# Value sums of the first attention in half lumps of 256 columns, spread over the steps

### What is the reference?

```python
Q = jnp.einsum('bsd,hkd->bhsk', x, WQ)
K = jnp.einsum('bsd,hkd->bhsk', x, WK)
V = jnp.einsum('bsd,hkd->bhsk', x, WV)
scores = jnp.einsum('bhqd,bhkd->bhqk', Q, K) / math.sqrt(d_k)
scores = jnp.where(causal, scores, -jnp.inf)
probs = jax.nn.softmax(scores, axis=-1)
attn = jnp.einsum('bhqk,bhkv->bhqv', probs, V)
return jnp.einsum('bhsv,hdv->bsd', attn, WO)
```

### What does the change do?

Each lump's value sums are cut at column 256 of the lump into two parts. For the first two groups one part is placed in nearly every step, for the third group the parts are spread in the same way over its steps, and the last group keeps its places with both parts together. The lump's semaphore is raised after its second part. The flag that starts a PSUM bank afresh is set only for the first matmul of a bank.

```diff
+        def value_parts(h):
+            first, left = [], CH // 2
+            rest = []
+            for kt, qc, q, c, m in half_segments(h):
+                n = min(m, left)
+                if n > 0:
+                    first.append((kt, qc, q, c, n))
+                if m > n:
+                    rest.append((kt, qc, q + n, c + n, m - n))
+                left -= n
+            return first, rest
...
-                at_ = 2 * NH * g_ + (NH + 2 + h_ if g_ == GROUPS - 1 else 12 + 3 * h_ // 2 if g_ == GROUPS - 2
-                                     else max(13, 12 + 2 * h_))
-                VALUES.setdefault(min(at_, ITEMS), []).append((g_, h_))
+                if g_ == GROUPS - 1:
+                    VALUES.setdefault(min(at_, ITEMS), []).append((g_, h_, (0, 1)))
+                    continue
+                for part_ in (0, 1):
+                    i_ = 2 * h_ + part_
+                    at_ = 2 * NH * g_ + (12 + 3 * i_ // 4 if g_ == GROUPS - 2 else max(12 + min(i_, 1), 11 + i_))
+                    VALUES.setdefault(at_, []).append((g_, h_, (part_,)))
...
-            def values(g, h):
+            def values(g, h, parts=(0, 1)):
...
-                for kt, qc, q, c, w_ in half_segments(h):
+                for kt, qc, q, c, w_ in [seg for part in parts for seg in value_parts(h)[part]]:
                     for j in range(HG):
                         m = nc.tensor.matmul(bank[6 + qc][32 * j:32 * j + 32, q:q + w_],
                                              v0[:, kt, HG * g + j, :], probs_of(g, j // 2, h)[:, j % 2, c:c + w_],
-                                             start=kt == 0, stop=h == NH - 1, skip_group_check=True)
-                m.then_inc(n.pv, 1)
+                                             start=kt == 0 and q == 0, stop=h == NH - 1, skip_group_check=True)
+                if 1 in parts:
+                    m.then_inc(n.pv, 1)
...
-                for g, h in VALUES.get(v, ()):
-                    values(g, h)
+                for g, h, parts in VALUES.get(v, ()):
+                    values(g, h, parts)
```

More of the change, by code:

```diff
@@ L1020, in attn0_tensor @@
                         subtract(*PROJECT[k - 2])
-                for g, h in VALUES.get(v, ()):
-                    values(g, h)
+                for g, h, parts in VALUES.get(v, ()):
+                    values(g, h, parts)
                 if piece_at(v) is not None:
                     tokens(piece_at(v))
-            for g, h in VALUES[ITEMS]:
+            for g, h, _ in VALUES[ITEMS]:
                 if h == NH - 1:
```

### What does the profiler show before the change?

One profiled execution on the slowest core, in us unless ns is written; L12 is line 12 of the kernel. 1 busy time (PEld: TensorE's weight loads), 2 busy tenths in 40 slices (PEclk: granted clock), 3 DMA queues, 4 the chain that ended last, 5 costly groups with the idle time before them and its releaser, 6 DMA issues.

```text
span 558.4 us, 10892 instructions; the slowest of 8 cores (542.4 to 558.4 us)
## 1 busy us (share of the span) xinstructions
PE 498.4 (89%) x4289; PEld 315.7 (57%) x4289; DVE 360.4 (65%) x978; ACT 324.2 (58%) x463; POOL 185.5 (33%) x235
## 2 busy tenths in 40 slices
PE   7999999987768788798889998999999977799986
PEld 4677776853222323232357776778587634467755
DVE  5966867576977787851178679631831777777553
ACT  3777687514475665647539877763253045848724
POOL 5655547200012222212103424359440127245400
PEclk9899999999995999967999999999977876878877
DMA  7622323110000000000000211000130022211000
GB/s 162 213 89 78 104 74 114 38 39 2 1 0 1 1 1 1 2 1 1 2 1 0 71 35 48 2 11 1 33 73 0 1 56 58 54 35 30 2 1 9
DMA packets 12244, 20.24 MB, mean 36 GB/s; under 512 B 3225, under 2 KB 6690, under 8 KB 12066
## 3 DMA queue, kind: packets, MB, share of 16 engines
q1 hardware_dynamic: 12194, 19.55, 12.6%
HBM read 12.04 MB, written 4.33 MB: 29 GB/s over the span
## 4 chain that ended last, share of the span: by engine, by line
PE 70%; DVE 15%; ACT 9%; issue 3%; DMA 1%; SPq 1%; ACTq 0%; DVEq 0%
PE psum L536 16%; PE psum L295 9%; PE psum L296 8%; PE psum L297 8%; PE psum L961 7%; ACT arena L1069 4%; PE psum L916 3%; PE psum L941 2%; DVE mx L1134 2%; DVE x L612 2%; DVE mx L1892 2%; PE psum L344 2%; PE psum L1613 1%; PE psum L1585 1%; PE psum L672 1%
## 5 line engine op out<-in xcount | busy, mean ns | idle before, releaser
L576 ACT ACTIVATE arena<-psum,b 128x1024 f32<-128x1024 f32 (+1 forms) x80 | 82.9, 1041 | 34.3 <-PE psum L297 33.8
L1134 DVE TENSOR_REDUCE mx<-psum 128x8 f32<-128x1024 f32 x72 | 85.5, 1219 | 23.5 <-PE psum L941 18.3
L1069 ACT ACTIVATE arena<-psum 128x1024 f32<-128x1024 f32 x72 | 71.5, 1025 | 36.9 <-PE psum L916 36.6
L454 POOL TENSOR_TENSOR arena<-arena 128x512 f16<-128x512 f32 x48 | 54.8, 1162 | 100.3 <-ACT arena L463 100.3
L536 PE MATMUL psum<-ws,arena 128*128 128x128 f32 x640 | 79.2, 278 | 4.0 <-DVE x L612 4.0
L536 PEld LDWEIGHTS psum<-ws,arena 128*128 128x128 f32 x640 | 76.2, 192 | 8.8 <-issue 5.9
L1111 POOL TENSOR_SCALAR_AFFINE_SELECT arena<-arena 128x256 f32<-128x256 f32 x64 | 26.0, 406 | 146.5 <-ACT arena L1069 146.5
L612 DVE SCALAR_TENSOR_TENSOR x<-psum,gw,x 128x128 f32<-128x128 f32 x144 | 39.1, 341 | 31.3 <-PE psum L536 25.9
L295 PE MATMUL psum<-uH,ws 128*128 128x512 f16 x128 | 49.2, 384 | 0.2 <-ACT arena L576 0.2
L296 PE MATMUL psum<-uH,ws 128*128 128x512 f16 x128 | 49.2, 385 | 0.0
L297 PE MATMUL psum<-uL,ws 128*128 128x512 f16 x128 | 49.0, 383 | 0.0
(11 more groups left out here) (314 smaller groups left out, 1119.4 us busy)
## 6 DMA issues: line engine op xcount, KB each, us to landing
kept<-ws SPq DMA_DIRECT2D x8, 512.0 KB, 3.5
ws<-kept SPq DMA_DIRECT2D x8, 512.0 KB, 3.6
arena<-arena SPq DMA_DIRECT2D x24, 128.0 KB, 2.3
arena<-in_W SPq DMA_DIRECT2D x6, 384.0 KB, 6.1
arena<-in_PJ SPq DMA_DIRECT2D x2, 512.0 KB, 6.4
ws<-in_W SPq DMA_DIRECT2D x6, 128.0 KB, 6.1
x<-in_x SPq DMA_DIRECT2D x2, 256.0 KB, 3.8
arena<-in_W SPq DMA_DIRECT2D x2, 256.0 KB, 4.8
```

What stands on the lines that cost most here:

```text
L454: nc.gpsimd.tensor_tensor(fL[:, i % 2, r], fh[:, n % HB, r], fH[:, i % 2, r], ALU.subtract).then_inc(f.lo, 1)
L576: nc.scalar.activation(dst, pre, func, bias=bias).then_inc(f.act, 1)
L1069: nc.scalar.activation(probs_of(g, hp, h).rearrange("p j n -> p (j n)"), slot0("s", v), ACT.Exp, scale=float(DH0) ** -0.5).then_inc(n.exp, 1)
L1134: nc.vector.reduce_max(mx0[:, b % 2, :, at:at + 3 * step + 1:step], o_.rearrange("p (j s n) -> p j s n", j=2, n=P), AX_X).then_inc(n.mxd, 1)
```

### What were the times without the change?

| | us |
|---|---|
| median of three runs | 553.93 (553.3 to 555.79) |
| profiled execution, its own time | 560.16 |
| its span, slowest core (core 7) | 558.4, mean granted clock 0.906 |
| its span, core 6 | 556.5, clock 0.910 |
| its span, core 2 (shortest) | 542.4, clock 0.958 |
| TensorE busy, core 7 | 498.4 (89%) |
| VectorE / ScalarE / GpSimd busy, core 7 | 360.4 / 324.2 / 185.5 |
| value sums, core 7 | 177.4 to 275.4 in the span, 480 records |

### What did the forecast say?

In the first two groups a chain of waits, no full engine, was taken as the bound: 17 pairs at 0.28 us give 4.8 us, less 0.6 for slow-clock stretches, so 549.7 us, range 546.3 to 553.8.

### Faster or slower?

Change in run time: -1.2%.

| | before | after |
|---|---|---|
| median of six runs each, us | 554.86 | 549.04 |
| ratio of the runs | 1 | 0.9876 (0.9829 to 0.9922) |
| span of the slowest core in the profile, us | 558.4 | 545.9 |
| first to last exponential of the first attention, mean of eight cores, us | 115.5 | 110.7 |

The kernel is 1.2% faster, 6.9 us by the ratio, 4.3 to 9.5 by its interval; the medians differ by 5.8. In some executions, whatever the kernel, the cores of one die run at a lower granted clock and the time is some per cent longer, as in one of the six after (574.14 us): medians are of all runs, ratios and compared spans leave such runs out. The single profiled execution of before was a long one for its kernel, so its span is not the measure; the first attention is 4.8 us shorter in the mean of the eight cores.

A forecast was written before the change was run, and what follows sets the result against it.

The forecast's parts named there:

- The step that was to bring the gain: First two groups: half a lump in every step gives TensorE 1.23 us against the exponential's 1.03, closing the maxima tile's wait.
- its 0.28 us: First two groups: predicted saving for each pair of steps, from 2.83 us to an estimated 2.55.
- the parts' price: Value sums: 352 matmuls instead of 240 over the same columns, priced at nothing.
- the engines' sums of work: Two steps of the first two groups, once the wait closes: 2.46 us by TensorE, 2.44 by VectorE plus its row work.
- VectorE's 2.55: First two groups: estimated time of two steps after the change, from VectorE's 2.44 us plus its row work.
- TensorE's sum: First two groups: TensorE's work of 0.39 + 0.50 + 0.34 us in each step, 2.46 for two.
- 17 pairs of steps at 0.28 us: First two groups: the total predicted gain, 4.8 us, with 7.1 us of waits ahead of maxima tiles leaving room.
- the wait at this copy: Where a group's sums are copied: TensorE's longest wait for the exponential, 1.3 us, was to stay.
- the third group was said to gain nothing: Third group of the first attention: no gain predicted there, nor in the last group.
- 0.6 us were taken off for stretches at 1.2 GHz: First two groups: at that clock TensorE is full and gains nothing; 0.6 us deducted because some cores have such stretches.
- The two counts of exponentials: Evidence for the clock deduction: in 20 us core 7 did 11 at mean clock 0.74, core 2 did 13 at 1.00.

### Why was the prediction right, and where its steps were off?

The prediction was 549.7 us, 4.2 us less than before; 549.04 was measured, and by the ratio of the runs the gain is 6.9 us (4.3 to 9.5). The direction and the place were right. The step that was to bring the gain had the wrong reason, the gain of single pairs of steps was spread far wider than its 0.28 us, and the parts' price and the third group were not nothing.

**The main cause.** With a lump nearly every second step, two plain steps of the first two groups (one unmasked maxima tile in each, no transposes of a finished group's sums) were bound by a chain of maxima tile (0.39 us), value lump (1.00), score (0.34), exponential (1.03) and gaps. There are two such chains, one over the even and one over the odd steps, and the one with the lump in it sets the pace. Halving the lump takes 0.43 us out of that chain and puts the other half into the other chain, which has room for it. The pace followed the larger part one for one: with whole lumps of 1.00 us on the chain two plain steps took 2.89, with the lump cut at 384 columns, so that the steps carried 384 and 128 in turn, 2.68 with a part of 0.79 us, and with halves of 0.57 us 2.46. With the lump cut but both parts left together they took 2.78 to 2.90 as before (2.78 where the shorter row transpose, 0.28 us, stands in the maxima tile's place). At the full clock the second group took 28.8 us before, 27.2 with the uneven cut, and 26.2 with halves in the first two groups alone. The first group's best core took 27.9 before and 25.3 with halves in the first two groups alone. That is 5.2 us in the two groups.

**The wait that was to close.** The prediction said that the maxima tile after a step without a lump waits for the exponential, because that step has too little work of TensorE's to hide it, and that half a lump there closes the wait, so that the engines' sums of work set the pace (2.46 us for TensorE and an estimate of 2.55 with VectorE's row work). This step failed in its reason, although the chain that the prediction set out from already had the lump in it. Idle matmuls of 256 columns put into the empty steps, with the lumps left whole, filled the wait and gained nothing: 28.8 us for the second group as before, with TensorE busy 26.7 us of it instead of 23.2, and 0.9979 of the time (0.9938 to 1.002). Work in the empty step is not what pays; the lump's way out of the other chain is. VectorE's 2.55 did not bind: two plain steps took 2.46, with VectorE busy about 2.0 of them. TensorE's sum came nearer: after the change it is busy 2.38 us of the 2.46, so the chain (0.39 + 0.57 + 0.34 + 1.03 us and 0.13 of gaps) and TensorE's own work are now almost equally long, and that the predicted 2.46 equals the chain's is a coincidence of numbers. Around the masked steps after (core 7, 196.4 to 198.6) TensorE's own work alone is the chain.

TensorE's program order is what makes the lump part of the chain: its operands are ready long before (the last exponential needed by the lump that starts at 190.18 on core 7 before was done at 178.25), but it stands behind the maxima tile that waits, and the next score stands behind it. The Trainium skill, "TensorE: Matmul & The Clock Gate", section "The mechanism", says that matmuls start and end strictly in program order; the trace agrees, for in the kernel before the lump starts at 190.18, the moment the maxima tile of 189.79 is through.

**The sum.** The prediction added 17 pairs of steps at 0.28 us to 4.8 us, against 5.2 measured at the full clock, and that the two are close is partly luck. Of the nine pairs of the second group only three are plain; they gained 0.43, 0.32 and 0.43 us, 1.2 of the group's 2.6. Two others gained 0.29 and 0.41, the masked ones 0.03 and 0.11. The pair at the end of the group, where the sums are copied out, gained 0.83, and the pair that opens the group lost 0.30. The prediction said that the wait at this copy stays. It did not: TensorE's wait there fell from 1.3 to 0.9 us, and the copy began 1.08 us behind the exponential of the step with the last part, where it had begun 1.91 us behind; about 0.4 of that is the half lump that stands ahead of it in place of a whole one.

**The price of the parts, and the third group.** The additional matmuls were priced at nothing, and the third group was said to gain nothing. The cut as such is free: with both parts together a lump took 1.00 us as before. But each part that stands alone took 0.57 us instead of 0.50. In the third group, where TensorE's waits came to 2.4 us in 19.5 before, this cost: its stretch went from 19.5 to 20.1 us and the busy time of its sums from 9.62 to 10.49; with that group's lumps put back together it took 19.5 again, and 9.66 on the sums.

**The clock.** 0.6 us were taken off for stretches at 1.2 GHz. The two counts of exponentials beside it, 11 and 13 in 20 us, each hold one copy of the sums: they are 10 and 12. In the one profiled execution of each kernel the cores' time at 1.2 GHz in the first attention was 31.6 us in the mean before and 28.2 after. With the lumps cut but left together it was 28.2 as well, and there the first attention took 114.6 us, where the change took 110.7: so the clock is not where the gain comes from.

**The balance.** 5.2 us less the third group's 0.6 is 4.6, and the first attention was 4.8 us shorter in the mean of eight cores (115.5 to 110.7). By groups this agrees less well, because the stretches at 1.2 GHz lay elsewhere: the first group was 4.3 us shorter (its time at 1.2 GHz 10.9 us before, 5.4 after), the second 1.4 (2.1 and 4.7), the third 1.2 longer (1.3 and 3.0); the last group was 0.6 longer and the steps ahead of the first 0.8 shorter. The cores' spans in all runs that enter the ratios (18 of before, made with the experiments, and 5 after) come near the sum. By an estimate from them, a straight line for all kernels together, a core is 3.9 us shorter for each 0.01 of mean granted clock; reckoned with it to the same clock, the mean core was 4.1 us shorter than before with the change, 4.3 with the spreading in the first two groups alone, 3.0 with the uneven cut, 0.5 with the idle matmuls and 0.0 with the cut alone. The time, though, is the slowest core's. The mean core went from 548.7 to 544.0 us, the slowest of the eight from 553.1 to 546.8: it stood 4.4 us above the mean before and 2.8 after. These 1.6 us are most of the rest up to 6.9, and they go with the clock of the slowest core, 0.936 in the mean before and 0.943 after, where the mean of all cores was 0.946 and 0.948. Whether the change brings that about or chance does stays open.

### What carries over to other kernels?

Where engines hand tiles to each other through a small ring, follow the chain of waits over two turns and look for the piece that stands in it without belonging to it: its place in the program order decides, and the largest piece in any turn sets the pace, so divide it evenly. Filling another engine's wait with work gains nothing unless that work is taken out of the chain. Dividing pays until the engine's own work is as long as the chain. Where the engine is already full, leave such pieces whole, since each separate one costs a fixed time beside its columns.

### What did the hardware show beside that?

A batch of value sums at the full clock (fp32, four column groups) took 1.00 us on the chain for 512 columns, 0.79 for 384 and 0.57 for 256: about 0.21 us for every 128 columns, which leaves 0.14 us that do not go with the columns (an estimate from the three). A whole lump took 1.00 us whether it was one piece or cut, so this goes with a batch that stands by itself and not with each matmul. The third group agrees: four of its nine lumps are split over two steps, and four times 0.14 comes to the 0.6 us by which its stretch grew.

The first group's stretch at 1.2 GHz is uneven over the cores. In the one profiled execution of each kernel, four cores had a mean clock of 0.67 to 0.72 in 177 to 205 us before, four had 0.69 to 0.72 with the cut alone, and one had 0.71 after. Cores with the long stretch took 33.7 us from step 12 to step 30 before, the others 27.9 to 29.9. In the second group it went the other way: half of the cores ran all of it at the full clock before (28.8 us), none after, where it took 27.7 to 29.2. What decides which core keeps its clock when, the runs don't show.
